# Experts' rows gathered instead of scattered into slots, and small operations of the scan moved between engines

### Which function is being tuned?

```python
aff = x @ centroids.T                     # [2048, 8]
onehot = one_hot(argmax(aff, axis=1), 8)  # each row goes to one expert
xhat = (x - mean(x)) * rsqrt(var(x) + 1e-5)
xn = xhat[None] * ln_g[:, None] + ln_b[:, None]
h = relu(einsum('etd,efd->etf', xn, w1) + b1[:, None])       # 128 -> 512
y = x[None] + einsum('etf,edf->etd', h, w2) + b2[:, None]    # 512 -> 128
a = sigmoid(aff).T[:, :, None]
out = einsum('te,etd->td', onehot, a * y + (1 - a) * x[None])
```

### Which lines change?

In the scan, three small operations of VectorE go to ScalarE (two scale vectors, one row of sums scaled), and one to GpSimd as two (the layer norm's shift). In the experts, rows are normalised straight into `x4`, and all affinities stay in one PSUM bank. ScalarE makes the payload (128 columns), which goes to DRAM in row order. The place of each row is split into slot and place in the slot by rounding; from two one-hot arrays in rounded fp32, 16 small matmuls give for each slot place the row number and whether it is filled. These numbers drive 23 gathers, the first six issued before the slots begin and the others one per slot, each into its own buffer; the same numbers give the targets of the returns. The array of cleared slots and its writes are gone, and the loops over slots are written out, with constants in the waits.

```diff
 E = 8
 SL = NT + E
+USED = SL - 1
+AHEAD = 6
...
 
+                if c == 3:
+                    a.wait_ge(S("scales_in"), 64)
+                    p.link(a, nc.scalar.activation(p.half_s1[:], p.scales[:, 0, :], ACT.Copy, scale=0.5), "act_step")
+                    for m in range(FB):
+                        ins = nc.scalar.activation(p.s12[:, m:m + 1], p.half_s1[:, m:m + 1], ACT.Copy, scale=p.scales[:, 1, m:m + 1])
+                    ins.then_inc(S("silu_scales"), 1)
+                if c == HALF_DONE - 1:
+                    p.after(a, "c_squared", NT // 2 - 1)
+                    nc.scalar.activation(ss[:, p.half(0)], ss[:, p.half(0)], ACT.Identity, scale=LN_EPS / DI,
+                                         bias=p.bias[:, 3:4]).then_inc(S("c_eps"), 1)
                 if c == HALF_DONE:
                     p.layer_root(a, 0, ss)
...
-            v.wait_ge(S("scales_in"), 64)
-            p.link(v, nc.vector.tensor_scalar(p.half_s1[:], p.scales[:, 0, :], 0.5, None, ALU.mult), "dve_step")
-            nc.vector.tensor_tensor(p.s12[:], p.half_s1[:], p.scales[:, 1, :], ALU.mult).then_inc(S("silu_scales"), 1)
-            mixer_eps(p, v, 0)
+            v.wait_ge(S("c_eps"), 1)
+            p.after(v, "c_stats", NT // 2 - 1)
             p.layer_variance(v, 0, ss)
             body(HALF_DONE, 0)
-            p.layer_factors(v, 0)
+            p.root_inverse(v, 0, "layer", p.rstd_o)
             for c in range(HALF_DONE + 1, NT):
                 body(c, c % 2)
 
@@ -923,6 +933,11 @@
             for c in range(NT - 1):
                 sources(c + 1, 1 - c % 2)
                 terms_summed(g, nc.gpsimd, c, c % 2)
+                if c == HALF_DONE:
+                    half = p.half(0)
+                    g.wait_ge(S("layer_rstd"), 1)
+                    p.link(g, nc.gpsimd.tensor_tensor(p.shift_o[:, half], p.mom[:, half, 0], p.rstd_o[:, half], ALU.mult), "pool_step")
+                    nc.gpsimd.tensor_scalar(p.shift_o[:, half], p.shift_o[:, half], -1.0, None, ALU.mult).then_inc(S("layer_stats"), 1)
...
-                sp.wait_ge(S("clear_set"), 1)
-                p.load(sp, "slots_cleared", p.slots.rearrange("(n p) d -> p n d", p=P), p.clear[:])
...
-                p.link(g, nc.gpsimd.memset(p.clear[:, :, 0:D], 0.0), "pool_step")
-                g.wait_ge(S("route_in"), 16)
-                nc.gpsimd.tensor_copy(p.clear[:, :, D], p.route[:, slice(*ROUTE[4])]).then_inc(S("clear_set"), 1)
...
+                for n in range(2):
+                    sp.wait_ge(S("payload_set"), (n + 1) * NT // 2)
+                    p.load(sp, "rows_kept", p.rows.rearrange("(c p) d -> p c d", p=P)[:, p.half(n), :], pay[:, p.half(n), :])
...
+                t.wait_ge(S("route_in"), 16)
+                nc.tensor.matmul(pi[:, 0:P], p.ones, upto, start=True, stop=True).then_inc(S("iota_summed"), 1)
+
+                def turn(c):
+                    t.wait_ge(S("f_normed"), c + 1)
+                    if c >= 2:
+                        t.wait_ge(S("f_xt_out"), c - 1)
+                    nc.tensor.transpose(pt[:, c % 2, 0:P], x4[:, c, :], p.ident).then_inc(S("f_turned"), 1)
+
+                turn(0)
+                for c in range(NT):
+                    if c < NT - 1:
+                        turn(c + 1)
+                    t.wait_ge(S("f_xt_out"), c + 1)
+                    nc.tensor.matmul(aff[:, c, :], p.xt[:, c % 2, :], cent[:], start=True, stop=True).then_inc(S("f_multiplied"), 1)
...
+                t.wait_ge(S("tile_hot"), 1)
+                for c in range(NT):
+                    if c % 4 == 0:
+                        t.wait_ge(S("row_hot"), c // 4 + 1)
+                    ins = nc.tensor.matmul(pn[:, 0:2 * USED], row_hot[:, c, :], tile_hot[:, c, :, :].rearrange("p a q -> p (a q)"),
+                                           start=(c == 0), stop=(c == NT - 1))
+                ins.then_inc(S("slots_numbered"), 1)
...
+                xt_out(0)
+                p.layer_root(a, 5, p.eps_rows)
+                for c in range(NT // 2):
+                    p.layer_scaled(a, 5, slice(c, c + 1))
+                    if c < NT // 2 - 1:
+                        xt_out(c + 1)
+                p.x_stats_act(a, 7)
+                a.wait_ge(S("xhat_var"), 2)
+                nc.scalar.activation(ratio[:], ratio[:], ACT.Sqrt).then_inc(S("xhat_root"), 1)
+                for c in range(NT // 2, NT):
+                    xt_out(c)
+                a.wait_ge(S("xhat_scale"), 1)
+                for c in range(NT):
+                    a.wait_ge(S("f_normed"), c + 1)
+                    nc.scalar.activation(pay[:, c, :], x4[:, c, :], ACT.Copy, scale=ratio[:, c:c + 1]).then_inc(S("payload_set"), 1)
                 a.wait_ge(S("aff_bounded"), 1)
                 nc.scalar.activation(gate[:], gate[:], ACT.Exp, scale=-1.0).then_inc(S("gate_exp"), 1)
...
-                def normed(c, k):
-
-                    p.after(v, "f_turned", c - 2)
-                    p.normalise(p.x, p.xn[:, k, :], c).then_inc(S("f_normed"), 1)
-                    p.after(v, "f_normed", c)
-                    nc.vector.tensor_copy(tile(x4, c), p.xn[:, k, :]).then_inc(S("f_kept"), 1)
...
-                    nc.vector.tensor_copy(tile(aff, c), pa[:, k, 0:E]).then_inc(S("f_aff_out"), 1)
...
+                def normed(c):
+                    p.normalise(p.x, x4[:, c, :], c).then_inc(S("f_normed"), 1)
+
+                p.layer_variance(v, 5, p.eps_rows)
+                normed(0)
+                p.layer_factors(v, 5)
+                for c in range(1, NT // 2):
+                    normed(c)
+                second_scale(0)
+                v.wait_ge(S("iota_summed"), 1)
+                nc.vector.tensor_scalar(row_iota[:], pi[:, 0:P], -1.0, None, ALU.add).then_inc(S("iota_out"), 1)
                 v.wait_ge(S("route_in"), 16)
+                step(nc.vector.tensor_scalar(spare[:], unfilled[:, 0:USED], -1.0, None, ALU.mult))
+                p.row_stats(v, 5)
+                p.x_stats(v, 7)
+                second_scale(1)
+                for c in range(NT // 2, NT):
+                    normed(c)
+                v.wait_ge(S("xhat_root"), 1)
+                nc.vector.reciprocal(ratio[:], ratio[:]).then_inc(S("xhat_scale"), 1)
+
+                v.wait_ge(S("f_multiplied"), NT)
+                step(nc.vector.tensor_reduce(top[:], aff, X, ALU.max))
+
+                step(nc.vector.tensor_tensor(hot[:], aff, per_row(top[:], E), ALU.is_equal))
                 step(nc.vector.tensor_tensor(pos[:], hot[:], rank.unsqueeze(1).to_broadcast([P, NT, E]), ALU.mult))
                 step(nc.vector.tensor_reduce(first[:], pos[:], X, ALU.max))
                 nc.vector.tensor_tensor(hot[:], pos[:], per_row(first[:], E), ALU.is_equal).then_inc(S("one_hot"), 1)
+                v.wait_ge(S("one_hot"), 1)
+                nc.vector.tensor_reduce(share[:], hot[:].rearrange("p c e -> p e c"), X, ALU.add).then_inc(S("shared"), 1)
                 p.sum_runs(v, "one_hot", hot_runs)
-                nc.vector.tensor_reduce(share[:], hot[:].rearrange("p c e -> p e c"), X, ALU.add).then_inc(S("shared"), 1)
-                v.wait_ge(S("gate_exp"), 1)
-                step(nc.vector.tensor_scalar(gate[:], gate[:], 1.0, None, ALU.add))
-                step(nc.vector.reciprocal(gate[:], gate[:]))
...
-                nc.vector.tensor_copy(slot[:], slot_f[:]).then_inc(S("slots_ready"), 1)
-
-                step(nc.vector.tensor_tensor(before[:], ends[0:1, 3:4, :].to_broadcast([1, SL, E]),
-                                             per_row(tiles[0:1, :], E), ALU.is_le))
+
+                step(nc.vector.tensor_scalar(slot_tile[:], slot_f[:], 1.0 / P, 0.5 / P - 0.5, ALU.mult, ALU.add))
+                step(nc.vector.tensor_scalar(slot_tile[:], slot_tile[:], ROUND, None, ALU.add))
+                step(nc.vector.tensor_scalar(slot_tile[:], slot_tile[:], ROUND, None, ALU.subtract))
+                step(nc.vector.scalar_tensor_tensor(slot_f[:], slot_tile[:], -float(P), slot_f[:], ALU.mult, ALU.add))
+                step(nc.vector.tensor_tensor(tile_hot[:, :, 1, :], tiles[:, 0:USED].unsqueeze(1).to_broadcast([P, NT, USED]),
+                                             per_row(slot_tile[:], USED), ALU.is_equal))
+                nc.vector.tensor_tensor(tile_hot[:, :, 0, :], tile_hot[:, :, 1, :], per_row(numbers, USED), ALU.mult).then_inc(S("tile_hot"), 1)
+                v.wait_ge(S("iota_out"), 1)
+                for n in range(4):
+                    some = slice(4 * n, 4 * n + 4)
+                    nc.vector.tensor_tensor(row_hot[:, some, :], row_iota[:].unsqueeze(1).to_broadcast([P, 4, P]),
+                                            per_row(slot_f[:, some], P), ALU.is_equal).then_inc(S("row_hot"), 1)
+
+                step(nc.vector.tensor_tensor(before[:], ends[0:1, 3:4, :].to_broadcast([1, USED, E]),
+                                             per_row(tiles[0:1, 0:USED], E), ALU.is_le))
```

(143 more changed lines are left out.)

44 lines of the change are left out of this document (5 added, 39 removed).

### Where does the old version spend its time?

The page is one execution under the profiler, slowest core; times in us unless marked ns, Lnnn a source line. Parts: engine busy times, 40 slices in busy tenths (PEclk is TensorE's granted clock), DMA queues, the critical chain, the costliest instruction groups (busy, mean ns, idle before and its releaser), DMA issues. The chain is left out here.

```text
span 675.6 us, 8497 instructions
## 1 busy us (share of the span) xinstructions
PE 516.0 (76%) x2606; PEld 414.0 (61%) x2606; DVE 419.6 (62%) x1036; ACT 232.8 (34%) x543; POOL 269.4 (40%) x268
## 2 busy tenths in 40 slices
PE   4956619999998999478899999469699761088850
PEld 2633207888886787356788888348598751088850
DVE  4539996898899885785444350669423374067647
ACT  2782501112212132344323542440366340034433
POOL 0005750877876678066141622230011034524433
PEclk9988858999999899689999999779899955579995
DMA  6000010000000000220000000650000100111122
GB/s 241 2 0 0 0 39 1 2 0 1 1 1 0 1 0 1 91 66 0 1 0 0 0 0 0 256 94 1 0 1 1 33 1 20 43 45 55 55 72 89
DMA packets 21700, 20.54 MB, mean 30 GB/s; under 512 B 4512, under 2 KB 18976, under 8 KB 21280
## 3 DMA queue, kind: packets, MB, share of 16 engines
q1 hardware_dynamic: 20384, 17.49, 8.6%
q0 software_dynamic: 1280, 2.63, 1.2%
HBM read 14.85 MB, written 5.26 MB: 30 GB/s over the span
## 5 line engine op out<-in xcount | busy, mean ns | idle before, releaser
L791 PE MATMUL terms_psum<-x_scaled,scores 128*128 128x256 f32 x512 | 117.0, 383 | 1.2 <-DVE terms L885 1.2
L791 PEld LDWEIGHTS terms_psum<-x_scaled,scores 128*128 128x128 f32 x512 | 96.2, 193 | 13.6 <-issue 1.4
L673 POOL TENSOR_TENSOR x_scaled<-x_heads,source_scale 128x512 f32<-128x512 f32 x62 | 67.0, 1112 | 8.3 <-PEq L136 8.3
L255 POOL TENSOR_TENSOR x_res<-x_res,layer_out 128x128 f32<-128x128 f32 x48 | 22.7, 504 | 106.6 <-ACT layer_out L248 106.6
L1038 PE MATMUL hidden_psum<-hidden_high,mlp_weights_high 128*128 128x512 f32 x128 | 51.0, 399 | 6.7 <-ACT gelu_out L1109 2.6
L1038 PE MATMUL hidden_psum<-hidden_low,mlp_weights_high 128*128 128x512 f32 x128 | 49.9, 390 | 0.0
L1038 PE MATMUL hidden_psum<-hidden_high,mlp_weights_low 128*128 128x512 f32 x128 | 49.9, 390 | 0.0
L1845 ACT ACTIVATE expert_hidden<-slot_up_psum,slot_vecs 128x128 f32<-128x128 f32 x96 | 27.4, 368 | 64.5 <-PE slot_up_psum L1808 64.5
L664 POOL TENSOR_TENSOR terms<-terms 128x768 f32<-128x768 f32 x15 | 27.2, 1814 | 51.3 <-DVE terms L858 51.3
L858 DVE TENSOR_TENSOR terms<-terms_psum,target_scale 128x768 f32<-128x768 f32 (+1 forms) x32 | 34.7, 1086 | 20.5 <-PE terms_psum L796 20.5
L673 DVE TENSOR_TENSOR x_scaled<-x_heads,scale_psum 128x512 f32<-128x512 f32 x75 | 46.0, 680 | 0.0
(11 more groups left out here) (285 smaller groups left out, 1205.2 us busy)
## 6 DMA issues: line engine op xcount, KB each, us to landing
expert_w<-in_ew1T SPq DMA_DIRECT2D x1, 2048.0 KB, 7.8
expert_w<-in_ew2T SPq DMA_DIRECT2D x1, 2048.0 KB, 12.2
slots<-clear_slots SPq DMA_DIRECT2D x1, 1548.0 KB, 10.3
slot_rows<-slots SPq DMA_DIRECT2D x24, 64.5 KB, 1.8
x_res<-in_L_attn_x SPq DMA_DIRECT2D x4, 256.0 KB, 4.0
level_mask<-in_level_masks SPq DMA_DIRECT2D x1, 1024.0 KB, 10.2
mlp_late_weights<-in_h1T SPq DMA_DIRECT2D x1, 1024.0 KB, 5.2
mlp_late_weights<-in_h2T SPq DMA_DIRECT2D x1, 1024.0 KB, 8.9
```

Source lines behind the costliest of these rows:

```text
L255: self.nc.gpsimd.tensor_tensor(self.x[:, c, :], self.x[:, c, :], self.ao[:, c, :], ALU.add).then_inc(self.sem("x_added"), 1)
L673: return engine.tensor_tensor(heads(xs[:, k, level, :]), heads(p.xb[:, c, :]), e, ALU.mult)
L791: nc.tensor.matmul(p_terms[:, l, :], gm[:, k, j, r, :], xs[:, k, j, r * DI:(r + 1) * DI], start=(n == 0), stop=(n == len(parts) - 1))
```

### What were the times without the change?

| | before |
| --- | --- |
| median of 3 runs | 676.81 us (676.5 to 677.88) |
| the profiled execution | 677.49 us, span 675.6 us |
| TensorE busy in the span | 516.0 us (76%) |
| VectorE busy | 419.6 us (62%) |
| ScalarE busy | 232.8 us (34%) |
| GpSimd busy | 269.4 us (40%) |
| chunks of the scan, start to start (187.49, 197.62, 207.75 us) | 10.13 us |
| VectorE's wait for TensorE's terms in each chunk | 1.1 us |
| GpSimd beside VectorE's lines 894, 934, 238 | additions from 207.71 (1.81 us), 209.60 (1.28 us), 220.64 (1.81 us) |
| from 541 us: scaled tiles added by GpSimd; their statistics from VectorE | end at 544.5 and 547.5 us |
| slots, start to start at clock 1.00 | 2.27 us |
| 537 to 557 us: rows normalised and multiplied with the centroids | clock 0.54 |
| 557 to 567 us: places of the rows worked out | clock 0.50 |
| 567 to 590 us: rows scattered | TensorE idle, clock 0.50 |
| 590 to 600 us: first slots | clock 0.55 |
| 600 to 650 us: slots | clock 1.00, TensorE busy 45.0 of 50 us |

### Did it help?

Change in run time: -3.7%.

The changed kernel took 652.12 us (median of 4 runs, 650.0 to 656.33), the kernel before 677.35 us in the same comparison: a ratio of 0.9634 with a 95% interval of 0.9581 to 0.9687, or about 25 us less. The profiled execution took 650.0 us, its span is 648.2 us.

What follows compares the result with a forecast made beforehand. VectorE was taken as nearly the scan's limit, and 16 serial scatters as delaying the first slot. From 676.8 us, scan 4.3, router and way 23 and one slot 2.3 came off, 2.8 went back: about 650; predicted 649.5, range 643 to 656.

Steps and rivals of the forecast that it cites:

- the scatter chain: Way into the slots: 16 serial scatters replaced; first weights near 569 instead of 591.9 us, some 23 us earlier with router's gain.
- Router and way together: Router's end and way into the slots: first slot's weights some 23 us earlier.
- The rivals: Follow-ups' rivals: better slots gave most gain (scatter-free total falls under 8 us); written-out loops shorten slots 3 us or more.
- Router: Router: copies of x4 and affinities leave VectorE, about 3.5 us; gate's bound goes behind the critical steps, 1.9 us.
- the gate's bound: Router: small VectorE operation of 2.02 us beside a GpSimd operation goes behind the critical steps, gaining 1.9 us.
- TensorE's clock stays low in the router and the first slots: Router and first slots: TensorE's clock stays at 0.5, as before.
- Scan: Scan's chunk pair with extra work: three held operations leave VectorE, the rest fits mostly into its wait; about 4.3 us gained.
- the holds: Scan: three tiny VectorE operations take 1.80, 1.25, 1.57 us, each ending with a GpSimd addition; their like take 0.17.
- Slots: Expert slots: one less saves 2.3 us; two indirect DMAs per slot and the first return's wait take back 2.5 to 3.
- The wait of the first return: First slots: the first return waits for six gathers, part of the 2.5 to 3 us taken back.
- The case in which it would have ended slower: Slots: gathers sharing the returns' queue land late, each slot over 3.5 us; 680 us in total, chance of slower 0.02.
- The sum: Whole kernel: 676.8 - 4.3 - 23 - 2.3 + 2.8, about 650 us.

### Why was the prediction right, and which of its terms were off?

The forecast was 649.5 us (643 to 656) and a gain almost for certain; measured are 652.12 us against 677.35.

**The main cause: the scatter chain.** The claim was that the 16 indirect scatters, issued one after another by GpSimd every 1.26 us, stood whole between the routing and the first slot, while a list of sources by small matmuls and gathers needs some 9 to 10 us. From the row sums to the first slot's weights it was 25.86 us before and 9.17 after, 16.7 us of the 25.2 gained. Router and way together were forecast at 23 us and measured 22.4. I had not counted that the first gather lands 2.7 us after its issue, so that scaling of the first turned slot began 2.69 us after its weights, and not 1.01 as before; that leaves 15.0. The kernel before with its scatters replaced by one plain store, which leaves out the sorting by expert, took 660.98 us against 677.54, 16.6 us less, 14.9 of them in this stretch (11.00 us remained). The rivals, that the slots themselves run better or that written-out loops help, fell: the slots took 59.8 to 62.4 us in four executions with gathers and 59.98 us before, and the kernel before with nothing but its loops written out took 676.26 us (ratio 0.9982, interval 0.9963 to 1.0001).

**Router: right.** Forecast 3.5 us for copies taken from VectorE and 1.9 us for the gate's bound moved behind; measured 5.73 us in all, of which 3.8 up to the affinities' maxima. The bound, which took 2.02 us beside GpSimd's payload product, takes 0.17 us. No run undid the router's edits one by one, so its split between copies and bound is read from two traces; its length is not luck of one execution (24.1 to 24.3 us in five traces with the new router, 29.9 to 30.3 in three with the old). The forecast that TensorE's clock stays low in the router and the first slots held too: 0.50 from 550 to 565 us, 0.55 to 570, then 1.00.

**Scan: the mechanism right, the size off.** Forecast was 4.3 us. Three small VectorE operations ended with the GpSimd addition beside them and took 1.80, 1.25 and 1.57 us. Put back into the changed kernel they took 1.80, 1.24 and 1.58 us again, and the scan 158.92 instead of 156.12 us: 2.8 us. The step that was off is that the holds count almost in full and what stays fits into VectorE's wait for the terms. One of the operations that stay, an addition of 128x8, moved up beside GpSimd's addition and took 0.93 us instead of 0.17; and the holds had themselves filled a wait of 1.05 us for TensorE's terms, which is back without them. The two are 1.8 us of the 4.6 us that the holds lasted. The 4.98 us between the first two traces hold 2.2 us more because TensorE, idle for 2.74 us behind the holds, came back at the lower clock in that execution (mean 0.64 to 0.68 of 2.4 GHz, a mixture of the levels 1.2 and 2.4). With the same holds it stayed at 1.00 in two other executions and fell in part in a fourth. That the 4.98 us lay near the forecast of 4.3 was luck.

The Trainium skill, SBUF — State Buffer, section "Who interferes with whom", says that VectorE and GpSimd share a pair of SBUF ports which one of them holds for a whole instruction: VectorE takes it for a `tensor_scalar` in its two-port mode, and its read half for any instruction with two SBUF inputs, against a GpSimd instruction that reads SBUF. The traces agree: the `tensor_scalar` forms and the two operations on two SBUF tensors (the shift and the addition) end within 0.03 us of GpSimd's addition, the aggregation of row statistics and the reciprocal, with one input each, take 0.64 and 0.18 us beside it, and a fill by GpSimd, which reads nothing, holds a `tensor_scalar` too.

**Cleared slots: not in the sum, and nearly nothing.** I left out what the removed fill by GpSimd did at the start of attention: four VectorE normalisations took 3.04 us beside it and 1.11 without. With the fill put back the kernel took 653.7 us against 652.6. Without the fill the start of attention is 2.7 us shorter, but 1.6 us of that are lost later in it: after a pause of 5.3 us TensorE starts again at the lower clock (0.50) in both kernels, and with the fill it is back at 1.00 some 4 us later, without it only after 9 to 10.

**Slots: the sum right, one of its two reasons wrong.** Forecast was 2.3 us for one slot less and 2.5 to 3 back, since two indirect DMAs per slot take GpSimd 2.5 us and the first return has to wait for six gathers. Measured: the slots took 59.98 us before and 59.81 and 62.44 us in two executions of the changed kernel, with 23 slots instead of 24. In the steady part a round of gather and return takes 2.57 us. The wait of the first return did not occur: the sixth gather was issued by 569.90 us, and GpSimd stood idle for 2.17 us until the first output was there. With the gathers replaced by plain reads from SyncE, in row order, the slots took 56.86 us and the kernel 647.19 us, 5.4 less. With gathers GpSimd has no pause over 0.31 us in the 43 us from the first return to the last gather: its issuing now sets the slots' pace. The case in which it would have ended slower, over 3.5 us for each slot, came for single slots only (up to 4.15 us from one output to the next).

**What is left of the gap.** The sum gave 27 us; the medians gave 25.2. The scan's term was up to 1.5 us too large, the landing of the first gather (1.7 us) was missing, and the slots' term was up to 2 us too favourable; attention gave 1.1 us that I had not counted. The three misses on one side come to more than the 1.8 us between the sum and the medians; that the total came so near is in part luck. The clock also moves the MLP between executions of the same kernel: from the end of the scan to attention it was 150.5 us in one and 153.1 in the other. That spread, and not the change, is why the medians can't settle terms of 1 us; the stretches of the traces do.

### What carries over to other kernels?

Count what a serial chain of small indirect DMAs costs by its issue, 1.26 us apiece here, and see whether it stands between two stages: reversing a scatter into a gather lets the first piece start the next stage. Once gathers and returns share the issuing engine, its issue time per slot (2.57 us here) can become the period, and should be set against the period without them (2.30 with plain reads). And a tiny VectorE operation costs what GpSimd is doing beside it: look for small shapes with long durations, but expect the hold to find the next such operation when one is taken away.

### What did the runs show of the hardware that I had not expected?

- Beside a GpSimd fill of 128x3072, which only writes, four VectorE normalisations took 3.04 us instead of 1.11; the first two ended within 0.14 us of the fill's end.
- A VectorE reciprocal of 128x8 started beside a GpSimd addition took 0.18 us, where an addition of two 128x8 tensors in the same place took 0.93.
- The same idle time of TensorE, 2.74 us, was followed by the lower clock in two of four executions (mean 0.64 to 0.68 in one, 0.78 to 0.88 in the other) and not in the other two; the scan took 161.1, 160.1, 158.9 and 158.9 us.
- With a hold of 1.9 us taken away at the start of attention, TensorE stayed at the lower clock for longer after a later pause, in every trace (81.9 to 82.0 us instead of 80.0 to 80.4 for the rest of attention).
- One store of 1 MB in pieces of 516 bytes, issued at 567.01 us, had landed at 575.06 us (8.1 us), where 16 scatters of the same rows, the first issued at 567.20, had landed at 588.63 (21.4 us).
